# Gates loaded per partition with x, coefficients on GpSimd, the first x tile split in two parts

### Which function is being tuned?

```python
g = jnp.einsum('bsd,edf->ebsf', h, Wg)
u = jnp.einsum('bsd,edf->ebsf', h, Wu)
expert_outs = jnp.einsum('ebsf,efd->ebsd', jax.nn.silu(g) * u, Wd)
expert_output = jnp.einsum('be,ebsd->bsd', gating_probs, expert_outs)
shared = jnp.einsum('bsf,fd->bsd', jax.nn.silu(h @ Sg) * (h @ Su), Sd)
sg = shared_gate_prob[:, :, None]
return (1.0 - sg) * expert_output + sg * shared
...
x = x + _L0_cond_ref(x, fside_Bx8_0, condB_sharedgateprob[:, None], ...)
x = x + _L1_cond_ref(x, itok_B_0_8, ...)
```

### What was edited?

The host repeats the gates for every partition and puts them in front of tile 0 of x, so that one load brings both. GpSimd works out the coefficients on all partitions, those of expert 0 first; the broadcast product, its bank copy and the one-partition tensors are gone. x_hi and x_lo of tile 0 are made in two halves of 256 columns, and the first half of x_lo stands ahead of w_hi. gx of the second group (tile 1, expert 0) is made one step earlier, between the silus of steps 0 and 1, and the third w_lo and h_lo of step 0 stand later on VectorE.

```diff
-GX_AT[1] = [(1, 0), (1, 1)]
-GX_AT[2] = [(1, 2), (1, 3)]
...
-            sp.dma_start(cols(x_full, 0, N), xT[0]).then_inc(x_loaded[0], 16)
+            sp.dma_start(gates_x[:, 0:GATES + N], gates_x0).then_inc(x_loaded[0], 16)
...
@@ tensor
-                    pe.wait_ge(x_hi_ready, 1)
+                    pe.wait_ge(x_hi_ready, 2)
...
-                    pe.wait_ge(x_lo_ready, 1)
+                    pe.wait_ge(x_lo_ready, 2)
...
-            for i in range(WARM_UP):
+            for _ in range(WARM_UP):
                 nc.tensor.matmul(moe_ps[0][:, :], warm[:, 0:P], warm[:, :], start=True, stop=True)
-                if i == COEF_AT - 1:
-                    pe.wait_ge(ones_row_ready, 1)
-                    pe.wait_ge(coef_row_ready, 2)
-                    nc.tensor.matmul(coef_ps[:, 0:NE * B], ones_row[:, :], coef_row[:, :],
-                                     start=True, stop=True).then_inc(coef_spread, 1)
...
@@ scalar
-            act.dma_start(gates_row[:, :], gates).then_inc(gates_loaded, 16)
...
-            nc.scalar.activation(cols(x_hi, 0, N), cols(x_full, 0, N), ACT.Copy).then_inc(x_hi_ready, 1)
-            act.wait_ge(coef_ready, 1)
+            for half in (0, 1):
+                nc.scalar.activation(cols(x_hi, half, HALF), cols(x_full, half, HALF), ACT.Copy).then_inc(x_hi_ready, 1)
+            act.wait_ge(first_coef_ready, 1)
             for q in range(BATCHES):
                 gated_x_hi(0, q)
             weight_hi(0, 1)
             for n in range(LAST + 1):
                 silu_of(n)
                 if n == 0:
+                    gated_x_hi(1, 0)
+                    gated_x_hi(1, 1)
+                if n == 1:
                     weight_hi(0, 2)
+                    gated_x_hi(1, 2)
+                    gated_x_hi(1, 3)
+                    act.wait_ge(coef_ready, 1)
                 if n > 0:
                     hidden_hi(n - 1)
...
@@ vector
-            (ones_row, rest_row, coef_row, copy of coef_ps to coef)
+            def first_x_lo(half):
+                dve.wait_ge(x_hi_ready, half + 1)
+                nc.vector.tensor_tensor(cols(x_lo, half, HALF), cols(x_full, half, HALF), cols(x_hi, half, HALF),
+                                        ALU.subtract).then_inc(x_lo_ready, 1)
+
+            first_x_lo(0)
             dve.wait_ge(w0_loaded[0], 16)
             nc.vector.tensor_scalar(cols(w_hi, 0, F), cols(w_full, 0, F), W_SCALE, None,
                                     ALU.mult).then_inc(w_first_hi_ready, 1)
-            (x_lo of tile 0 in one)
+            first_x_lo(1)
             weight_lo(0, 0)
-            dve.wait_ge(coef_ready, 1)
             for q in range(BATCHES):
                 gated_x_lo(0, q)
             weight_lo(0, 1)
+            gated_x_lo(1, 0)
+            gated_x_lo(1, 1)
             for n in range(LAST + 1):
+                if n == 2:
+                    hidden_lo(0)
                 hidden_of(n)
...
-                if n == 0:
+                if n == 1:
                     weight_lo(0, 2)
-                if n > 0:
+                    gated_x_lo(1, 2)
+                    gated_x_lo(1, 3)
+                if n > 1:
                     hidden_lo(n - 1)
...
@@ gpsimd
+            pool.wait_ge(x_loaded[0], 16)
+            per_expert = gates_in[:, 0:B * (NE - 1)].rearrange("p (b e) -> p e b", b=B)
+            shared_in = gates_in[:, B * (NE - 1):]
+            nc.gpsimd.tensor_scalar(rest[:, :], shared_in, -X_SCALE, X_SCALE, ALU.mult, ALU.add).then_inc(rest_ready, 1)
+            pool.wait_ge(rest_ready, 1)
+            nc.gpsimd.tensor_tensor(coef[:, 0:B], per_expert[:, 0], rest[:, :], ALU.mult).then_inc(first_coef_ready, 1)
+            nc.gpsimd.tensor_scalar(coef[:, (NE - 1) * B:], shared_in, X_SCALE, None, ALU.mult)
+            nc.gpsimd.tensor_tensor(coef[:, B:(NE - 1) * B].rearrange("p (e b) -> p e b", b=B), per_expert[:, 1:],
+                                    rest[:, :].rearrange("p (o b) -> p o b", o=1).to_broadcast([P, NE - 2, B]),
+                                    ALU.mult).then_inc(coef_ready, 1)
```

More of the change, by code:

```diff
@@ L19 @@
 WARM_UP = 8
-COEF_AT = 5
+GATES = B * NE
 W_COLS = 3 * F
@@ L89, with build @@
 X_AFTER = {1: 2, 2: 9, 3: 12}
-def build(nc, xT, weights, gates, language, w1, w2b2, b1, affine, out):
+def build(nc, gates_x0, xT, weights, language, w1, w2b2, b1, affine, out):
     with ExitStack() as ctx:
@@ L101, in sem @@
             return ctx.enter_context(nc.semaphore(name))
-        x_full = sb("x_full", [P, TILES * N], F32)
+        gates_x = sb("gates_x", [P, GATES + TILES * N], F32)
+        gates_in, x_full = gates_x[:, 0:GATES], gates_x[:, GATES:]
         x_hi = sb("x_hi", [P, TILES * N], F16)
@@ L111, in build @@
         warm = sb("warm", [P, F], F16)
[L112 to L115, removed]
+        rest = sb("rest", [P, B], F32)
         coef = sb("coef", [P, NE * B], F32)
@@ L147, in build @@
         back_ps = [adapt_ps, x2_ps]
-        coef_ps = x2_ps
         last_tile = TILES - 1
@@ L155, in build @@
         tail_y_ps = [gate_ps[0], up_ps[0]]
-        gates_loaded = sem("gates_loaded")
         ids_loaded = sem("ids_loaded")
@@ L165, in build @@
         warm_ready = sem("warm_ready")
-        ones_row_ready = sem("ones_row_ready")
         rest_ready = sem("rest_ready")
-        coef_row_ready = sem("coef_row_ready")
-        coef_spread = sem("coef_spread")
+        first_coef_ready = sem("first_coef_ready")
         coef_ready = sem("coef_ready")
@@ L227, in pair_slot @@
             return tensor[:, n % 2 * N:n % 2 * N + STEPS[n][4]]
-        gx_order = [(0, q) for q in range(BATCHES)] + [gq for n in sorted(GX_AT) for gq in GX_AT[n]]
+        gx_order = [(g, q) for g in (0, 1) for q in range(BATCHES)] + [gq for n in sorted(GX_AT) for gq in GX_AT[n]]
         gx_count = {gq: i + 1 for i, gq in enumerate(gx_order)}
@@ L236, in _ @@
         def _(sp):
-            sp.dma_start(cols(x_full, 0, N), xT[0]).then_inc(x_loaded[0], 16)
+            sp.dma_start(gates_x[:, 0:GATES + N], gates_x0).then_inc(x_loaded[0], 16)
             for third in range(2):
                 sp.dma_start(cols(w_full, third, F), weights[0, :, third * F:(third + 1) * F]).then_inc(w0_loaded[third], 16)
-            sp.dma_start(cols(x_full, 1, N), xT[1]).then_inc(x_loaded[1], 16)
+            sp.dma_start(cols(x_full, 1, N), xT[0]).then_inc(x_loaded[1], 16)
             sp.dma_start(cols(w_full, 2, F), weights[0, :, 2 * F:]).then_inc(w0_loaded[2], 16)
@@ L244, in _ @@
                 if e in (2, 3):
-                    sp.dma_start(cols(x_full, e, N), xT[e]).then_inc(x_loaded[e], 16)
+                    sp.dma_start(cols(x_full, e, N), xT[e - 1]).then_inc(x_loaded[e], 16)
             sp.dma_start(ids[:, :], language).then_inc(ids_loaded, 16)
@@ L592, in _ @@
                                     ALU.mult).then_inc(w_first_hi_ready, 1)
-            dve.wait_ge(x_hi_ready, 1)
-            nc.vector.tensor_tensor(cols(x_lo, 0, N), cols(x_full, 0, N), cols(x_hi, 0, N),
-                                    ALU.subtract).then_inc(x_lo_ready, 1)
+            first_x_lo(1)
             weight_lo(0, 0)
-            dve.wait_ge(coef_ready, 1)
             for q in range(BATCHES):
@@ L707 @@
     wd = wd.reshape(NE, CHUNKS, P, D).transpose(0, 2, 1, 3).reshape(NE, P, F)
+    xT = a["x"].reshape(TILES, N, D).transpose(0, 2, 1)
+    gates = np.concatenate([a["fside_Bx8_0"].reshape(1, -1), a["condB_sharedgateprob"].reshape(1, B)], axis=1)
+    gates = np.repeat(gates, P, axis=0)
     arrays = {
-        "xT": a["x"].reshape(TILES, N, D).transpose(0, 2, 1),
+        "gates_x0": np.concatenate([gates, xT[0]], axis=1),
+        "xT": xT[1:],
         "weights": np.concatenate([wg, wu, wd], axis=2),
-        "gates": np.concatenate([a["fside_Bx8_0"].reshape(1, -1), a["condB_sharedgateprob"].reshape(1, B)], axis=1),
         "language": a["itok_B_0_8"].reshape(1, B),
```

### What does the profiler show before the change?

How to read it: one execution, slowest core, us unless ns; L and a number is a source line. 1 busy time by engine, 2 the same in 40 slices (tenths; PEclk the granted TensorE clock), 3 DMA queues, 4 the chain that set the end, 5 groups by cost and what they waited for, 6 DMA issues and landing times. The chain is left out here.

```text
span 303.2 us, 4963 instructions
## 1 busy us (share of the span) xinstructions
PE 295.7 (98%) x1532; PEld 147.7 (49%) x1532; DVE 264.5 (87%) x592; ACT 225.8 (74%) x504; POOL 16.3 (5%) x25
## 2 busy tenths in 40 slices
PE   8999999999999999999999999999999999999992
PEld 2444444444444444444444444444444444688871
DVE  5799999998989898987779998699987899888895
ACT  5797878888878787877677776777776676788770
POOL 0200110200000000000010100101001010000001
PEclk9999999999999999999999999999999999999997
DMA  7990000014400000000000010000000000100001
GB/s 251 414 405 7 0 0 2 9 35 119 119 18 0 2 0 0 0 2 2 0 7 14 0 37 0 1 13 8 35 0 2 10 9 0 37 1 2 1 2 35
DMA packets 9133, 12.12 MB, mean 40 GB/s; under 512 B 3843, under 2 KB 6804, under 8 KB 9108
## 3 DMA queue, kind: packets, MB, share of 16 engines
q1 hardware_dynamic: 8962, 11.75, 11.4%
q10 hardware_dynamic: 146, 0.07, 0.1%
HBM read 10.76 MB, written 1.05 MB: 39 GB/s over the span
## 5 line engine op out<-in xcount | busy, mean ns | idle before, releaser
L432 ACT ACTIVATE silu<-gate_ps 128x512 f32<-128x512 f32 (+1 forms) x160 | 88.7, 554 | 64.5 <-PE gate_ps L296 63.8
L505 DVE SCALAR_TENSOR_TENSOR hidden<-silu,up_ps 128x512 f32<-128x512 f32 (+1 forms) x160 | 101.0, 631 | 29.7 <-PE up_ps L315 23.6
L511 DVE TENSOR_TENSOR h_lo<-hidden,h_hi 128x512 f16<-128x512 f32 (+1 forms) x160 | 101.8, 636 | 0.1
L437 ACT ACTIVATE h_hi<-hidden 128x512 f16<-128x512 f32 (+1 forms) x160 | 92.8, 580 | 2.7 <-DVE hidden L505 2.5
L312 PE MATMUL up_ps<-gx_lo,w_hi 128*128 128x512 f16 (+1 forms) x160 | 57.5, 359 | 0.4 <-DVE gx_lo L486 0.4
L290 PE MATMUL gate_ps<-x_hi,w_hi 128*128 128x512 f16 (+1 forms) x160 | 57.8, 361 | 0.0
L293 PE MATMUL gate_ps<-x_lo,w_hi 128*128 128x512 f16 (+1 forms) x160 | 57.7, 361 | 0.0
L296 PE MATMUL gate_ps<-x_hi,w_lo 128*128 128x512 f16 (+1 forms) x160 | 57.7, 361 | 0.0
L333 PE MATMUL moe_ps<-h_lo,w_hi 128*128 128x512 f16 (+1 forms) x160 | 57.3, 358 | 0.4 <-DVE h_lo L511 0.3
L309 PE MATMUL up_ps<-gx_hi,w_hi 128*128 128x512 f16 (+1 forms) x160 | 57.5, 359 | 0.0
L315 PE MATMUL up_ps<-gx_hi,w_lo 128*128 128x512 f16 (+1 forms) x160 | 57.3, 358 | 0.0
(11 more groups left out here) (74 smaller groups left out, 146.5 us busy)
## 6 DMA issues: line engine op xcount, KB each, us to landing
w_full<-weights SPq DMA_DIRECT2D x8, 768.0 KB, 11.2
affine_sb<-affine SPq DMA_DIRECT2D x16, 128.0 KB, 2.9
x_full<-xT SPq DMA_DIRECT2D x4, 256.0 KB, 5.7
w_full<-weights SPq DMA_DIRECT2D x3, 256.0 KB, 3.3
out_dram<-result SPq DMA_DIRECT2D x3, 256.0 KB, 2.0
w2b_sb<-w2b SPq DMA_DIRECT2D x16, 16.5 KB
w_sb<-w SPq DMA_DIRECT2D x16, 16.0 KB
b_sb<-b SPq DMA_DIRECT2D x16, 0.1 KB
```

Source lines behind the costliest of these rows:

```text
L432: nc.scalar.activation(pair_slot(silu, n), gate_ps[n % 2][:, 0:STEPS[n][4]], ACT.Silu, scale=1.0 / W_SCALE).then_inc(silu_ready, 1)
L437: nc.scalar.activation(h_slot(h_hi, n), pair_slot(hidden, n), ACT.Copy).then_inc(h_hi_ready, 1)
L505: nc.vector.scalar_tensor_tensor(out=pair_slot(hidden, n), in0=pair_slot(silu, n), scalar=HIDDEN_RESCALE, in1=up_ps[n % 2][:, 0:STEPS[n][4 ...
L511: nc.vector.tensor_tensor(h_slot(h_lo, n), pair_slot(hidden, n), h_slot(h_hi, n), ALU.subtract).then_inc(h_lo_ready, 1)
```

### What were the times without the change?

| | |
|---|---|
| median time | 304.58 us (304.58 to 305.06) |
| profiled execution | 304.97 us, span 303.2 us |
| PE busy | 295.7 us, 98% |
| DVE (VectorE) busy | 264.5 us, 87% |
| ACT (ScalarE) busy | 225.8 us, 74% |
| POOL (GpSimd) busy | 16.3 us, 5% |
| x tile 0, its load: issue, and start of x_hi | 0.75 us, 3.27 us |
| first w_hi on DVE, start | 4.54 us |
| w_lo of the first third (0.69 us), start | 5.48 us |
| DMA, rate in 2 to 5 us | 277 to 381 GB/s |

### What did the forecast say?

TensorE was taken as busy from 24 to 290 us, so only its opening counted. A late clock rise gave 0.45 us (304.1), an earlier one 1.3 us in all (303.3); 303.4 us was predicted, range 302.7 to 304.4.

### Did it help?

The edit hardly moved the run time (-0.32%).

The changed kernel takes 303.54 us (median of nine, 303.44 to 304.89) against 304.81 us (304.58 to 305.2), ratio 0.9968 with a 95% interval of 0.9954 to 0.9981. The nine are two groups: seven of 303.44 to 303.62 us and two of 304.75 and 304.89 us. The profile taken with them is of the 304.89 us execution, so a second series of the same kernel was profiled: five executions, 303.49 to 303.78 us, median 303.51, ratio 0.9958 (0.9945 to 0.9971).

A forecast was written before the change was run, and what follows sets the result against it.

The forecast's parts named there:

- The likelier case: TensorE's opening without the broadcast: full clock some us earlier, VectorE's chain then sets the pace; 1.3 us, 303.3 us, slightly likelier.
- TensorE's break ahead of gx_lo of step 4: TensorE's break at 14.24 us, 0.32 us lost, goes away as half of the second group's gx_lo moves into VectorE's idle time.
- the late case: TensorE's clock rises when it did before; earlier third product and vanished break give 0.45 us, 304.1 us; slightly less likely.
- the third product: Third product of the first step on TensorE, which waits for w_lo, goes some 0.2 us earlier than before.
- the slower case: TensorE's new pauses in the opening hold the clock low; 2 us more at half speed lose 1 us, 305.3 us.
- the loads behind it land some 0.2 us later: In the opening, the first load is 28% larger, so the loads behind it land some 0.2 us later.
- The strongest way to slower: TensorE's pauses, about 0.4 us before the first product and 0.2 before w_lo, hold the clock low longer: 305.3 us.

### Why was the prediction right, and which of its steps missed?

**The time.** 303.4 us was forecast, with 302.7 to 304.4, and 303.54 measured. The likelier case, an earlier clock worth 1.3 us in all, is what most executions show: 12 of 14 of the changed kernel took 303.44 to 303.78 us. In the trace of one of them (303.51 us, "common" below) the last product of up of step 4, behind which both kernels run alike, began 1.37 us sooner than before (13.10 against 14.47). About 0.07 us of this was gained up to the third product (6.25 against 6.32), 0.97 us from there to the tenth product behind the warm-ups, which opens up of step 1 (8.13 against 9.17), by the higher clock less a break of 0.24 us, and 0.33 us by TensorE's break ahead of gx_lo of step 4, which went away as forecast.

**Part of the closeness is luck.** The 1.3 us were taken off a median of 304.58 us, but the rows behind them come from an execution of 304.97 us, and nine executions of the same kernel now gave a median of 304.81. The terms given for the late case, 0.2 us for the third product and 0.32 for the break, add up to 0.52 and not to 0.45 us, and 1 us lost on top of its 304.1 us is 305.1, not the 305.3 named for the slower case.

**The main cause.** TensorE reaches 2.4 GHz earlier because the broadcast of the coefficients no longer stands among the warm-ups: products of 0.38 us begin at 6.57 us instead of 9.17. With a product of the broadcast's shape (one row by 144 columns, float32, 0.84 us) put back and nothing else, the median went from 303.51 to 304.69 us, none of the twelve executions was under 303.8 us, and in the trace the full pace began at 10.14 us. Two more full products behind the eight warm-ups, in about the same time, left it at 303.59 us. So the nearly empty product costs, not the delay of the first useful product. Whether TensorE standing idle for those 0.84 us would cost the same was not run. The broadcast does not set the moment alone: without it the full pace began at 5.21, 5.30, 6.44 and 6.57 us in four traces and at 9.54 in a fifth, with it at 7.54, 9.17 and 10.14. The Trainium skill (TensorE: Matmul & The Clock Gate, What you observe) has the clock rise only after sustained matmul activity, at a moment that varies from run to run; these traces agree, with 6.57 and 9.54 us for one and the same kernel.

**The gain needs the order too.** The prediction priced the new place of gx at the break of 0.32 us. With the full change but the old order the kernel took 304.66 us, so beside an early clock the order is worth 1.15 us. This term was mis-sized because a faster TensorE asks VectorE for more: its w_lo then met GpSimd's x_lo of the next tile and took 1.36 us instead of 0.68, and TensorE broke off twice, for 0.32 and 0.68 us. In the new order hidden of step 1, which reads PSUM and silu, stands there in its place and runs beside GpSimd at its usual pace (two in 1.27 us). The order alone, with the broadcast kept, gave 304.79 us, no gain either. In its trace the full pace began at 7.54 us and a break of 0.90 us followed, as two gx_lo of VectorE lay over GpSimd's work and took 2.04 us together, where the common execution needs 0.97. So in this trace the gain was lost to a collision; what the order would give without it is open.

**The late case missed.** The sum of 0.45 us for a clock that rises when it did was forecast to give 304.1 us; the two late executions of the changed kernel took 304.75 and 304.89 us, and the second of them is profiled ("late" below). From the 304.97 us of the profiled execution, the same sum would have given 304.5. The step that failed is "the loads behind it land some 0.2 us later", and with it that the third product of the first step goes 0.2 us earlier. x_hi of tile 0, which waits for the first load, starts at 3.78 us in the common execution and at 4.21 in the late one, against 3.27 before: 0.5 and 0.9 us later. From 3 to 4 us the DMA moved 188 GB/s in the late execution and 360 in the common one; why is open. In the late execution w_lo began at 6.00 us (5.48 before) and the third product went at 6.74 (6.32 before), with a pause of 0.75 us ahead of the first product. The full pace then came at 9.54 us, as the path to a slower result had it, but only 0.4 us later than before, and the break that went away paid for that.

**A cost not foreseen.** In the common execution w_lo did begin 0.23 us sooner (5.25 against 5.48), as forecast, yet the third product went only 0.07 us sooner. GpSimd's coefficients (0.54 us for the last of them, from 5.11 us) lie beside this w_lo, which takes 0.95 us instead of 0.68, and TensorE waits for it. So the new way of making the coefficients gives 0.27 us back there; what that is worth in the whole was not measured by itself. In the late execution the same work of GpSimd fell on the second half of x_lo, 0.68 us instead of 0.41.

**The strongest way to slower** was that TensorE's new pauses keep the clock low. The pause before the first product was 0.26 us in the common execution, and the clock did rise. With the old order of gx it was 0.42 us, and the very next product ran at the full pace (5.21 us). Among the profiled executions the late one is the only one with 0.75 us and the only one without the broadcast that rose late; that the pause is the reason was not tested by itself.

### What carries over to other kernels?

Warm-ups are worth what they do to the clock: look in the timeline for the first product at the full pace, and keep products of one row out of the stretch before it. A pause there of 0.26 or 0.42 us did no harm that shows; one of 0.75 us was seen once, with a late rise. When that makes TensorE faster, the next limit is the chain behind it; here neither the early clock nor the new order gave anything without the other (304.66 and 304.79 us), and together they gave 1.27 us, so a part must not be judged alone. Before taking such a zero for the worth of the part, look in its trace for a collision that the other part happens to avoid. Where one profile disagrees with the median of its series, take a second before explaining either.

### What did the runs show of the hardware?

- The granted clock of the profile reads 1.00 in every stretch of the opening, in all eight traces, while products of 512 columns take 0.63 us and follow at 0.42 us (1.2 GHz) or take 0.38 and follow at 0.22 (2.4 GHz). Here the level has to be read from the products.
- The moment of the rise differs between kernels that open TensorE alike: 9.17, 10.14 and 7.54 us for the first product at full pace with the same five warm-ups, broadcast and three warm-ups. It differs between executions of one kernel too: 6.57 and 9.54 us with eight warm-ups and no broadcast. What sets it within that range is open.
- VectorE and GpSimd hold each other up. An operation of VectorE with two inputs from SBUF stretched from 0.34 to 0.71, 0.80 and 1.32 us, and another from 0.68 to 0.95 and 1.36, each beside an operation of GpSimd; the small ones ended 0.14 to 0.15 us after GpSimd's, the large ones 0.54 to 0.55. The other way, with x_lo of tile 0 in one part, VectorE's x_lo began 0.19 us ahead of GpSimd's last coefficients and kept its 0.68 us, and those took 0.81 instead of 0.54. hidden, with one input from PSUM, did not stretch (0.68 and 0.69 us). The Trainium skill (SBUF — State Buffer, SBUF: two separate sides) calls the pair of ports they share an exclusive lock that an operation of VectorE with two inputs in SBUF takes as well as one of GpSimd that reads SBUF, and whoever starts first keeps it for the instruction. The traces agree where the starts lie 0.14 us or more apart; the gx_lo of 0.80 and 1.32 us have their starts 0.04 and 0.01 us ahead of GpSimd's (7.92 and 7.96, 8.64 and 8.65) and were held up all the same. A shift of 0.15 us went with a loss of 1.44 instead of 0.37 us for the pair of gx_lo.
